# Vision tower on one core: the stream-1 router products move behind expert tile 3, and five unread products are put round the turn of the expert weights

## The diff under test

A new function `idle_on(b, n)` issues n products of the averaging matrix with 288 columns of an old buffer into bank b of the accumulator memory. It waits for nothing, signals nothing, and nobody reads what it writes. In each round two of them stand where the router products of stream 1 stood, and three stand between the turn of the weights and the broadcast. The router products of stream 1 stand behind tile 3, ahead of the turn.

```diff
+                def idle_on(b, n):
+
+                    for _ in range(n):
+                        mm(PS[:, b, 0:HW], avg, piece(xn, 0), start=True, stop=True)
...
                 first_products(0)
                 var(3, 3)
                 first_products(1)
-                router(1)
+                idle_on(6, 2)
                 first_products(2)
                 first_products(3)
+                router(1)
                 weights_rows(0, 0)
+                idle_on(6, 3)
                 broadcast(0)
```

## The program it belongs to

```python
flat = _rmsnorm(x, ln2_w).reshape(-1, Cx)
probs = jax.nn.softmax(flat @ router_w.T, axis=-1)
tp, ti = jax.lax.top_k(probs, TOPK)                       # TOPK = 2
tp = tp / (jnp.sum(tp, axis=-1, keepdims=True) + 1e-09)
weights = jnp.sum(tp[..., None] * jax.nn.one_hot(ti, NE, dtype=flat.dtype), axis=1)
out = jnp.zeros_like(flat)
for e in range(NE):                                       # NE = 8
    hh = jax.nn.silu(flat @ w1[e].T) * (flat @ w3[e].T)   # w1, w3: 170 x 64
    out = out + weights[:, e:e + 1] * (hh @ w2[e].T)
return x + out.reshape(Bx, Tx, Cx)
```

## Where the time went without the edit

| | |
|---|---|
| time, median of 3 | 901.11 us |
| the profiled execution: its own time, its span | 901.56 us, 899.6 us |
| TensorE busy (PE) | 818.0 us, 91% |
| VectorE busy (DVE) | 756.9 us, 84% |
| ScalarE busy (ACT) | 512.9 us, 57% |
| GpSimd busy (POOL) | 218.4 us, 24% |
| mean granted TensorE clock | 0.971 |

### One profiled run, no edit

How to read it: one execution, slowest core, us unless ns; L and a number is a source line. 1 busy time by engine, 2 the same in 40 slices (tenths; PEclk the granted TensorE clock), 3 DMA queues, 4 the chain that set the end, 5 groups by cost and what they waited for, 6 DMA issues and landing times.

```text
span 899.6 us, 15942 instructions
## 1 busy us (share of the span) xinstructions
PE 818.0 (91%) x5278; PEld 582.6 (65%) x5278; DVE 756.9 (84%) x1740; ACT 512.9 (57%) x1630; POOL 218.4 (24%) x257
## 2 busy tenths in 40 slices
PE   1989997899997999899999799899999889979997
PEld 1655556687764655678776466577876555667885
DVE  7689876999889886799978998779997898878886
ACT  5654885444483686544457377644446548853443
POOL 8136101222105400122201620112220361012231
PEclk9999999999999999699999999969999999988999
DMA  5000000000100000000010000000000000000000
GB/s 202 2 1 1 1 1 1 1 1 15 40 1 1 1 1 1 1 1 1 15 40 2 0 1 1 1 1 1 15 1 14 2 0 1 1 1 1 2 15 14
DMA packets 11601, 9.09 MB, mean 10 GB/s; under 512 B 9856, under 2 KB 10112, under 8 KB 11520
## 3 DMA queue, kind: packets, MB, share of 16 engines
q1 hardware_dynamic: 11520, 8.08, 3.2%
HBM read 5.72 MB, written 2.36 MB: 9 GB/s over the span
## 4 chain that ended last, share of the span: by engine, by line
PE 76%; DVE 16%; POOL 3%; ACT 2%; issue 2%; DMA 0%; DVEq 0%; ACTq 0%
PE PS L1660 11%; PE PS L1531 6%; PE PS L1645 6%; PE PS L1649 6%; PE PS L1650 5%; PE PS L1646 5%; PE PS L1437 4%; PE PS L1561 3%; PE PS L1545 3%; DVE km L987 2%; PE PS L1459 2%; PE PS L1392 2%; PE PS L1447 2%; POOL km L483 2%; PE PS L1513 2%
## 5 line engine op out<-in xcount | busy, mean ns | idle before, releaser
L710 ACT ACTIVATE sg<-PS 128x384 f32<-128x384 f32 x264 | 129.0, 490 | 180.2 <-PE PS L1646 164.4
L1162 DVE TENSOR_TENSOR tg<-sg,PS 128x384 f32<-128x384 f32 x264 | 143.8, 547 | 20.7 <-ACT sg L710 13.9
L529 POOL TENSOR_TENSOR km<-tg,km 128x384 f32<-128x384 f32 x88 | 89.0, 1011 | 273.5 <-DVE tg L1162 234.8
L1171 DVE TENSOR_TENSOR km<-tg,km 128x384 f32<-128x384 f32 x176 | 122.8, 700 | 11.0 <-ACT km L704 5.2
L1645 PE MATMUL PS<-xs,w1h 128*128 128x384 f32 x264 | 104.1, 394 | 5.1 <-DVE xs L1139 5.1
L1660 PE MATMUL PS<-km,w2t 128*64 128x192 f32 x1056 | 108.2, 341 | 0.2 <-DVE km L1171 0.2
L1649 PE MATMUL PS<-xs,w3h 128*128 128x384 f32 x264 | 95.3, 361 | 3.9 <-DVE tg L1162 3.9
L659 ACT ACTIVATE t<-PS,ex 128x128 f32<-128x128 f32 x256 | 90.9, 388 | 11.4 <-DVE ex L1026 11.4
L1646 PE MATMUL PS<-xs,w1l 128*128 128x384 f32 x264 | 91.8, 348 | 0.0
L1650 PE MATMUL PS<-xs,w3l 128*128 128x384 f32 x264 | 91.7, 347 | 0.0
L1660 PEld LDWEIGHTS PS<-km,w2t 128*64 128x64 f32 x1056 | 69.4, 139 | 30.0 <-issue 21.7
(11 more groups left out here) (204 smaller groups left out, 1762.9 us busy)
## 6 DMA issues: line engine op xcount, KB each, us to landing
img<-in_x_dram SPq DMA_DIRECT2D x8, 288.0 KB, 3.9
out_dram<-ot SPq DMA_DIRECT2D x16, 144.0 KB, 2.5
km<-in_up_dram SPq DMA_DIRECT2D x2, 704.0 KB, 8.3
wt<-in_small_dram SPq DMA_DIRECT2D x1, 704.0 KB, 6.7
cst<-in_consts_dram SPq DMA_DIRECT2D x1, 544.0 KB, 5.3
w2t<-in_down_dram SPq DMA_DIRECT2D x1, 352.0 KB, 9.3
km<-in_small_dram SPq DMA_DIRECT2D x1, 192.0 KB, 5.4
km<-in_experts_dram SPq DMA_DIRECT2D x1, 64.0 KB, 6.4
```

Of the source, the lines that this page charges most:

```text
L529: nc.gpsimd.tensor_tensor(hh[:, n % HH], tg[:, n % 3], wbs[:, c % 2], ALU.mult).then_inc(s_hp.sem, 1)
L710: A(sg[:, n % 2], PS[:, n % 2, 0:CW], ACT.Silu).then_inc(s_sg.sem, 1)
L1162: V.tensor_tensor(tg[:, n % 3], sg[:, n % 2], PS[:, 2 + n % 2, 0:CW], ALU.mult).then_inc(s_tg.sem, 1)
L1171: V.tensor_tensor(hh[:, n % HH], tg[:, n % 3], wbs[:, c % 2], ALU.mult).then_inc(s_hd.sem, 1)
```

## Expected

It took TensorE's backlog before each round's first broadcast, long at the 0.50 clock, as the bound. About 1.4 us before and 1.5 us after the broadcast make 2.9 us in three rounds, plus 0.4 in the first: 9 us, 892.5 us, range 887 to 901.

## On the chip

The edit saved 0.81% of the run time.

The kernel after takes 892.87 us, the median of 4 runs (892.29 to 893.02), against 900.81 us for the kernel before; the ratio is 0.9919, with a 95% interval of 0.9901 to 0.9937. The profiled execution has a span of 891.1 us and a mean granted clock of 0.989, where the one before had 899.6 us and 0.971.

The account below looks back on a forecast made before the run.

Parts of the forecast that it names:

- The broadcast comes earlier: Start of each round's expert part: first broadcast some 1.4 us earlier in three rounds; 0.4 us gained in the first.
- the router products: Ahead of the first broadcast, in a round like the second: 1.19 instead of 1.91 us, 0.7 us saved.
- tiles 2 and 3: Ahead of the turn: 2.7 us would take half, saving 1.35, but about 1.0 is lost waiting for VectorE's gates.
- the turn with the wait behind it: Turn of the weights, ahead of the first broadcast: 0.35 us saved; the three unread products fit in the 1.16 us wait.
- the pair: Two unread products ahead of tile 2: about 0.5 us of issue in place of a 0.55 us wait.
- the clock holds: TensorE at the start of the expert part: granted clock expected to stay at 1.00 in most rounds.
- its rival: Clock falls anyway from later sparse router products and gate waits; broadcast about 1 us later a round, 905 us; slower 0.12.
- The time behind the broadcast: After the first broadcast: the recovered clock gives back about 1.5 us of VectorE's idle time in three rounds.
- tile 2's wait for VectorE's gate: In tiles 2 and 3: about 1.0 us of the 1.35 us saving lost waiting for VectorE's gates.
- The price of an unread product: Products of 288 columns: two took 0.75 us to the last's end; pair about 0.5 us of issue, three about 0.75.

## Looking back

### Why the prediction was right, and which of its terms were off

The prediction was 892.5 us with a range of 887 to 901; the change measured 892.87 us, against 900.81 before.

- **The main cause.** TensorE's clock no longer falls at the start of the expert part, because two dense products that nobody reads stand behind tile 1. With these two alone, and nothing moved, the kernel took 888.33 us against 899.02 beside it, and its mean granted clock was 0.991 to 0.999 against 0.968 to 0.980. With four products of 16 columns in their place, which filled the same wait (0.80 us against 0.97), it took 901.28 us, and the clock fell in every round. The prediction said that the clock would hold in most rounds; in the profile it held in three of four.
- **What the engine did before the fall.** In the kernel before, TensorE waited, did tile 1, waited again and then did the router's sparse products. The granted clock went from 1.00 to 0.50 (1.2 GHz) as these began in the second, third and fourth round, and just behind them in the first. The Trainium skill, page "TensorE: Matmul & The Clock Gate", section on the HAM clock gate, says that a block of the hardware sets the array's clock by how busy the engine has been lately, and knows two rates, 1.2 and 2.4 GHz. The trace agrees: undisturbed windows show 1.00 and low ones 0.50.
- **The broadcast comes earlier.** The forecast was 1.4 us in each of three rounds and 0.4 in the first. Measured from tile 1's first product to the first broadcast it was 1.35, 0.49 and 1.27 us, and 0.41 in the first. In the undisturbed second round the terms came out as forecast: the router products saved 0.79 us (forecast 0.7), tiles 2 and 3 saved 0.32 (0.35), the turn with the wait behind it 0.34 (0.35), and the pair cost 0.10 more than the wait it replaced (0). The 0.49 belongs to the third round, where the clock had fallen within tile 1, ahead of the pair; the broadcast came 7.42 us behind tile 1, not 6.6. So the prediction's step "the clock holds" missed in that round, and not in the way of its rival, which put the fall down to the gate waits and the late router products, and the time at 905 us. With the pair left out and the rest of the change kept, the clock fell at tile 2's waits (at about 368.3 us in the second round) and the kernel took 905.69 us, much as the rival had it.
- **The time behind the broadcast.** The forecast was that a recovered clock gives back 1.5 us of VectorE's idle time in three rounds. From the broadcast to the list of tile 10 the time fell by 1.31, 1.36 and 1.34 us in these rounds, and VectorE's idle time in that stage of the second round from 2.98 to 1.42 us. Both stages of all rounds give 7.5 us in the profiles, where 9 was forecast. The third round's early fall is most of the difference. The medians differ by 7.94 us, and the profiled spans by 8.5, as the profiled kernel after also ended sooner behind its last tiles, which the forecast did not have. That the median came within 0.4 us of the forecast 892.5 is in part luck.
- **The move is a cost of its own.** The prediction took off about 1.0 us a round for tile 2's wait for VectorE's gate, and treated the wait as given. It wasn't: it comes from taking the router products out of that place. With them there, no wait is left in tile 2, and they don't stand between tile 3 and the turn. The full change without the move took 889.46 us against 892.87, and tile 1 to broadcast 5.86 us against 6.59 at the same high clock: 0.73 us in each round. The move with none of the unread products took 903.19 us against 900.28.
- **The price of an unread product was mis-sized.** The prediction read a row "x2" of 0.75 us as two products of 288 columns, and put a pair at 0.5 us and three at 0.75. That row was one product: each of these float32 products leaves two rows. The pair took 0.81 us, and 1.33 us passed from the start of the three to the broadcast. It did little harm, and that was luck: the splitting of the turned weights lasts as long, so without the move the broadcast came 5.86 us behind tile 1 with the three and 5.85 to 5.90 without them. In the same way the router's twelve rows are six products, not the twelve that the description of the kernel before has.
- **The three unread products bring nothing.** With the move and the pair, 893.02 us without them and 892.87 with them. With the move and without the pair, where the clock is low, they cost: 905.69 us with them, 903.19 without.
- **The parts add up, roughly.** The pair alone is worth -10.7 us, the move alone +2.9 (+3.4 beside the five unread products), the three about 0: -7.8 or -7.3, against -7.9 measured. The 95% intervals of these figures reach from 2 to 4 us to either side, so the agreement to 0.1 us is luck. The prediction's total was right for the change as a whole; it did not see that the change held a gain of about 10.7 us and a cost of about 3.

What stays open is why the low stretches fall where they do in single executions. The profiled kernel after has others besides that of the third round, at 66, 503 and 714 us, where the profiled one before had only that at 66. The one at 503 made the way from tile 10 to the next round's tile 0 0.7 us longer (194.95 against 194.25); the one at 714 cost nothing that the rows show. The stretch at 66 us is in the profiles of four of the eight kernels and not in those of the other four, among them the one with the pair alone, though the code up to there is the same in all. It follows that one profile can't say in how many rounds a kernel keeps its clock; the medians and the clocks of all timed executions carry the comparison above. No run was made to find out why the stretches vary.

### What to carry to other kernels

Where the granted clock falls in every repetition of a stage, look at what TensorE did just before the fall, and try a few dense products that nobody reads in a wait there, ahead of the sparse ones. Test them by themselves: here two in the right place gave 10.7 us and three more elsewhere gave nothing. Leave short, sparse work where it fills a wait for another engine: moved next to the step that everyone waits for, the router products cost 0.73 us of their 0.96 in each round. A low clock is paid for twice, in TensorE's own path and in the idle time of the engines fed by it behind that path.

### What the runs showed of the hardware that was not expected

- An engine that looks busy in the rows can still lose its clock: the window from 366 to 369 us of the kernel with four sparse products shows TensorE busy 2.82 of 3 us while the clock went to a mean of 0.84, and to 0.50 in the next. A wait of 1.27 us had come just before it. The Trainium skill, page "Trainium Kernel Development and Optimization", in its note on reading a trace, calls matmul busy time a bad metric of how close a kernel is to roofline. Here it was also no guide to the clock.
- The total of TensorE's busy time is a poor measure of the gain: 818.0 us before and 814.1 after, with 20 more products (40 more rows) in it, and 801.5 with the pair alone.
- A stretch at the low clock can be long though TensorE works through most of it: in the kernel before it lasted from 366.7 us to 380.3 in the second round, with TensorE busy 11.76 of 13.6 us, but only from 151.7 to 155.0 in the first. The short one left its stage behind the broadcast at 11.40 us, the long ones made it 12.7 to 12.8.
